# Mixed attention: every row maximum reduced by VectorE, no difference jobs, and a new deal of the jobs over the chunks

## What was changed

The difference jobs go: no key difference on GpSimd, no relu on ScalarE, no leap on VectorE. Each of the 48 cross blocks of a step is a plain job with a plain reduction, and the waits for ring slots are on VectorE's reads alone. The 64 jobs are dealt anew: two between the halves of the scores (`BEFORE`, as before), one ahead of the values (`BETWEEN`) and one behind them (`AFTER`). In 10 of the 15 chunks that have one, the job behind the values is a narrow one (at most 384 columns).

```diff
-        GROUPS = 2 * CH
-        SELF_TURN, CROSS_TURN, CROSS_SUMS, SELF_SUMS = 26, 1, 5, 22
-        SELF_PAIRS = [[("both", t, a) for a in range(2)] for t in range(2)]
-        SELF_PAIRS += [[("self", t, j, a) for a in range(2)] for t in range(2, TT) for j in range(2)]
-        LEAPT = [(t, 0) for t in range(TT)] + [(t, 1) for t in range(2)]
-        PLAIN = [(t, 1) for t in range(2, TT)]
-        RISE_PAIRS = [[("cross", 0, t, j, 1 - a), ("rise", t, j, a)] for t, j in LEAPT for a in (1, 0)]
-        LEAP_PAIRS = [[("leap", t, j, a) for a in range(2)] for t, j in LEAPT]
-        OTHER_PAIRS = [[("cross", n, t, j, a) for a in range(2)] for t, j in PLAIN for n in range(NB)]
-        OTHER_PAIRS += [[("tail", j, a) for a in range(2)] for j in range(2)]
-        table = dict(zip((6, 8, 12, 16, 20, 24), SELF_PAIRS))
-        table.update(zip((3, 7, 9, 11, 13, 15, 17, 19, 21, 23, 25, 27), RISE_PAIRS))
-        table.update(zip((10, 14, 18, 22, 26, 30), LEAP_PAIRS))
-        table.update(zip((0, 2, 4, 28, 29, 31, 32, 33), OTHER_PAIRS))
...
+        SELF_TURN, CROSS_TURN, CROSS_SUMS, SELF_SUMS = 13, 0, 2, 11
+        def pair(*job):
+            return [job + (a,) for a in range(2)]
+        def crossed(t, a):
+            return [("cross", 0, t, 0, 1 - a), ("cross", 2, t, 0, a)]
+        plain = [job for t in range(TT) for n in range(NB) for job in pair("cross", n, t, 1)]
+        BEFORE = {0: plain[0:2], 1: plain[2:4], 2: plain[4:6], 3: crossed(0, 1), 4: crossed(0, 0), 5: crossed(1, 1), 6: pair("both", 1),
+                  7: crossed(1, 0), 8: pair("self", 3, 0), 9: crossed(2, 1), 10: pair("self", 3, 1), 11: crossed(2, 0),
+                  12: crossed(3, 1), 13: crossed(3, 0), 14: plain[6:8], 15: plain[8:10], 16: plain[10:12]}
+        BETWEEN = {1: plain[12], 3: plain[13], 4: plain[14], 5: ("cross", 1, 0, 0, 1), 6: ("cross", 1, 0, 0, 0), 7: ("cross", 1, 1, 0, 1), 8: plain[15],
+                   9: ("cross", 1, 1, 0, 0), 10: plain[16], 11: ("cross", 1, 2, 0, 1), 12: plain[17], 13: ("cross", 1, 2, 0, 0), 14: ("cross", 1, 3, 0, 1),
+                   15: ("cross", 1, 3, 0, 0), 16: plain[18]}
+        AFTER = {1: plain[19], 3: plain[20], 4: plain[21], 5: ("both", 0, 0), 6: ("both", 0, 1), 7: ("self", 2, 0, 0), 8: ("self", 2, 0, 1),
+                 9: ("self", 2, 1, 0), 10: ("self", 2, 1, 1), 11: plain[22], 12: ("tail", 0, 0), 13: ("tail", 0, 1), 14: ("tail", 1, 0),
+                 15: plain[23], 16: ("tail", 1, 1)}
...
         for it in range(STEPS):
+            more = it + 1 < STEPS
+            for c in range(CH):
+                before[it, c] = [add(job, it + 1) for job in BEFORE[c] if more]
+                between[it, c] = [add(BETWEEN[c], it + 1)] if more and c in BETWEEN else []
+                after[it, c] = [add(AFTER[c], it + 1)] if more and c in AFTER else []
+                if c == CROSS_TURN:
+                    after[it, c].append(add(("turn", 1), it))
+                if c == CROSS_SUMS and it > 0:
+                    after[it, c].append(add(("sums", 1), it - 1))
+                if c == SELF_SUMS:
+                    after[it, c].append(add(("sums", 0), it))
+                if c == SELF_TURN and more:
+                    after[it, c].append(add(("turn", 0), it + 1))
...
-                nc.gpsimd.tensor_tensor(kd[at % 2][:, :, :], kc[k][:, :, 2 * S:3 * S].bitcast(F32), kc[k][:, :, S:2 * S].bitcast(F32),
-                                        ALU.subtract).then_inc(kd_set, 1)
...
-                    nc.vector.tensor_tensor_reduce(larger[:, :], pM[:, slot, :], rise[:, x % RISES, :], -1.0, FAR, ALU.add, ALU.min,
-                                                   part[k][:, c, 1:2]).then_inc(job_read, 1)
...
-                        nc.scalar.activation(rise[:, x % RISES, :], pM[:, number % RING, :], ACT.Relu).then_inc(risen, 1)
...
-                if number - RING in rises:
-                    pe.wait_ge(risen, rises[number - RING] + 1)
-                elif number >= RING:
-                    pe.wait_ge(job_read, reads[number - RING] + 1)
+                if number >= RING:
+                    pe.wait_ge(job_read, number - RING + 1)
...
                     scores(it, c, 0)
-                    for number in group_jobs[it, 2 * c]:
+                    for number in before[it, c]:
                         make(number)
                     scores(it, c, 1)
-                    for number in group_jobs[it, 2 * c + 1][:-1]:
+                    for number in between[it, c]:
                         make(number)
                     if c > 0:
                         values(it, c - 1)
                     elif it > 0:
                         values(it - 1, CH - 1)
-                    for number in group_jobs[it, 2 * c + 1][-1:]:
+                    for number in after[it, c]:
                         make(number)
```

More of the change, by code:

```diff
@@ L1092, in mixed_attention @@
         RING = 3
[L1093 to L1096, removed]
         pM = r.ps("d_pM", [P, RING, S])
@@ L1102, in mixed_attention @@
         job_done, job_read, comb, ks_set, kc_set = (r.sem(n) for n in ("d_job_done", "d_job_read", "d_comb", "d_ks_set", "d_kc_set"))
-        risen, kd_set = (r.sem(n) for n in ("d_risen", "d_kd_set"))
         st_done, exp_done, pv_done, y_ready, rec_done, mean_done, z_ready = (r.sem(n) for n in (
@@ L1127, in mixed_attention @@
-        jobs, group_jobs, reads, rises = [], {}, {}, {}
+        SELF_TURN, CROSS_TURN, CROSS_SUMS, SELF_SUMS = 13, 0, 2, 11
[7 more added lines that the diff above has]
+                  12: crossed(3, 1), 13: crossed(3, 0), 14: plain[6:8], 15: plain[8:10], 16: plain[10:12]}
@@ L1129, in add @@
+        jobs = []
+        before, between, after = {}, {}, {}
+        first, last_of = {}, {}
+        FAMILY = {"both": "self", "tail": "cross"}
         def add(job, at):
@@ L1132, in add @@
             jobs.append((job, at))
[L1133 to L1136, removed]
-            return number
-        opening = [add(job, 0) for pair in SELF_PAIRS for job in pair] + [add(("turn", 0), 0)]
-        opening += [add(("cross", n, t, j, a), 0) for j in range(2) for t in range(TT) for n in range(NB) for a in range(2)]
-        opening += [add(("tail", j, a), 0) for j in range(2) for a in range(2)]
+            family = FAMILY.get(job[0], job[0])
@@ new lines, in add @@
+            first.setdefault((family, at), number)
+            last_of[family, at] = number
+            return number
+        opening = [add(job, 0) for t in range(2) for job in pair("both", t)]
+        opening += [add(job, 0) for t in range(2, TT) for j in range(2) for job in pair("self", t, j)] + [add(("turn", 0), 0)]
+        opening += [add(job, 0) for j in range(2) for t in range(TT) for n in range(NB) for job in pair("cross", n, t, j)]
+        opening += [add(job, 0) for j in range(2) for job in pair("tail", j)]
@@ L1157, in mixed_attention @@
         closing = [add(("sums", 1), STEPS - 1)]
         place = {entry: n for n, entry in enumerate(jobs)}
[L1159 to L1168, removed]
         def chunk(c):
@@ L1207, in row @@
                 q, done = ((qs, self_row), (qc, cross_row))[which]
-                sp.wait_ge(job_read, reads[place[("turn", which), it]] + 1)
+                sp.wait_ge(job_read, place[("turn", which), it] + 1)
                 for a in range(2):
@@ L1236, in _ @@
                 nc.gpsimd.memset(kc[k][:, :, :].bitcast(F32), 1.0).then_inc(kc_set, 1)
[L1237 to L1242, removed]
-                nc.gpsimd.tensor_tensor(kd[at % 2][:, :, :], kc[k][:, :, 2 * S:3 * S].bitcast(F32), kc[k][:, :, S:2 * S].bitcast(F32),
-                                        ALU.subtract).then_inc(kd_set, 1)
-            difference(1)
             for it in range(STEPS):
                 k = it % K
-                if it + 2 < STEPS:
-                    difference(it + 2)
                 pool.wait_ge(mean_done, it + 1)
@@ L1261, in _ @@
                 nc.vector.memset(ks[k][:, :, :].bitcast(F32), 1.0).then_inc(ks_set, 1)
-            for k in range(1, K):
-                nc.vector.memset(part[k][:, :, NB - 1:NB], FAR).then_inc(ks_set, 1)
             def read(number):
@@ L1295, in read @@
                                             AX.X, ALU.max, negate=True).then_inc(job_read, 1)
-                    if j == 1 and a == 1:
-                        dve.wait_ge(job_read, reads[number] + 1)
+                    if number == last_of["cross", at]:
+                        dve.wait_ge(job_read, number + 1)
                         nc.vector.tensor_reduce(negm[k][:, SELF:2 * SELF], part[k][:, :, :], AX.X, ALU.min).then_inc(comb, 1)
[L1299 to L1302, removed]
                 elif kind == "turn":
@@ L1322, in _ @@
             for it in range(STEPS):
[L1323 to L1326, removed]
+                for c in range(CH):
+                    for number in before[it, c] + between[it, c] + after[it, c]:
+                        read(number)
             for number in closing:
```

(13 more changed lines are left out.)

## The program it belongs to

```python
att = jnp.einsum('bhqd,bhkd->bhqk', q, k) * scale
att = jnp.where(causal[None, None], att, -jnp.inf)
y = jnp.einsum('bhqk,bhkd->bhqd', jax.nn.softmax(att, axis=-1), v)
...
attc = jnp.einsum('bhqd,bhkd->bhqk', qc, kc) * scale
y = y + jnp.einsum('bhqk,bhkd->bhqd', jax.nn.softmax(attc, axis=-1), vc)
```

## Where the time went without the edit

| | |
|---|---|
| time, median of 3 (lowest to highest) | 3145.37 us (3139.06 to 3149.63) |
| the profiled execution: its own time, its span | 3172.04 us, 3170.3 us |
| mean granted TensorE clock, profiled | 0.925 |
| PE, PEld busy | 2848.7 us (90%), 1650.9 us (52%) |
| DVE, ACT, POOL busy | 2031.9 (64%), 1637.8 (52%), 678.0 us (21%) |
| d_pM jobs of the cross part, L1406 | x1164, 472 ns median |
| rise: L1400 on PE, L1356 on ACT | x372 each, 497 and 597 ns median |
| leap on DVE, L1289 | x372, 691 ns median |
| reduce of a cross block on DVE, L1283 | x792, 680 ns median |
| key difference on POOL, L1243 | x31, 2374 ns mean |

### Its profile

One profiled execution on the slowest core, in us unless ns is written; L12 is line 12 of the kernel. 1 busy time (PEld: TensorE's weight loads), 2 busy tenths in 40 slices (PEclk: granted clock), 3 DMA queues, 4 the chain that ended last, 5 costly groups with the idle time before them and its releaser, 6 DMA issues. The chain is left out here.

```text
span 3170.3 us, 50045 instructions
## 1 busy us (share of the span) xinstructions
PE 2848.7 (90%) x18338; PEld 1650.9 (52%) x18338; DVE 2031.9 (64%) x4420; ACT 1637.8 (52%) x2225; POOL 678.0 (21%) x729
## 2 busy tenths in 40 slices
PE   6979999997898878999999999999999999754497
PEld 5855555554665644444444444444444444343487
DVE  6757777776435436777776767767676776266453
ACT  1323333333222222888887878778787787510232
POOL 0027777776000001000000000000000000033232
PEclk8989999999999995999998989989898999866699
DMA  6864444443698886244234234334244242221143
GB/s 213 314 200 125 125 124 126 127 127 101 230 316 297 292 273 128 48 92 93 64 76 93 68 73 93 68 72 93 54 86 93 56 84 49 69 78 48 57 122 63
DMA packets 276613, 389.31 MB, mean 123 GB/s; under 512 B 50605, under 2 KB 166667, under 8 KB 272176
## 3 DMA queue, kind: packets, MB, share of 16 engines
q1 hardware_dynamic: 258544, 358.11, 41.9%
q0 software_dynamic: 8640, 11.58, 1.7%
q10 hardware_dynamic: 9216, 16.78, 1.4%
HBM read 225.33 MB, written 164.86 MB: 123 GB/s over the span
## 5 line engine op out<-in xcount | busy, mean ns | idle before, releaser
L1343 ACT ACTIVATE d_prob<-d_pS 128x1024 f32<-128x1024 f32 (+4 forms) x1088 | 984.4, 952 | 203.2 <-PE d_pS L1440 154.0
L1453 PE MATMUL d_pY<-d_prob,d_v 128*32 128x512 f32 (+4 forms) x4352 | 567.0, 594 | 0.6 <-ACT d_prob L1343 0.6
L1283 DVE TENSOR_REDUCE d_part<-d_pM 128x1 f32<-128x512 f32 x792 | 518.5, 682 | 72.0 <-PE d_pM L1406 72.0
L1435 PE MATMUL d_pS<-d_qc,d_kc 49*128 49x512 f32 (+1 forms) x1664 | 555.5, 466 | 2.3 <-ACT d_prob L1343 2.3
L1406 PE MATMUL d_pM<-d_kc,d_qc 48*128 48x512 f32 x1164 | 478.0, 470 | 12.9 <-DMA d_kc<-c1h 4.2
L697 ACT ACTIVATE b_prob<-b_pS 128x1024 f32<-128x1024 f32 (+3 forms) x256 | 180.0, 703 | 381.3 <-PE b_pS L754 381.3
L1289 DVE CUSTOM_DVE_ANT_0 d_larger<-d_pM,d_rise 128x512 f32<-128x512 f32 x372 | 257.0, 691 | 134.0 <-PE d_pM L1406 97.2
L1406 PEld LDWEIGHTS d_pM<-d_kc,d_qc 48*128 48x128 f32 x1164 | 220.2, 197 | 190.5 <-DVE d_part L1283 80.0
L1356 ACT ACTIVATE d_rise<-d_pM 128x512 f32<-128x512 f32 x372 | 223.2, 600 | 184.0 <-PE d_pM L1400 183.4
L664 DVE RECIPROCAL b_rec<-b_pY 128x128 f32<-128x128 f32 x256 | 240.9, 944 | 50.8 <-PE b_pY L773 50.8
L1435 PEld LDWEIGHTS d_pS<-d_qc,d_kc 49*128 49x128 f32 (+1 forms) x1664 | 249.7, 192 | 26.7 <-ACT d_prob L1343 14.6
(11 more groups left out here) (262 smaller groups left out, 4952.9 us busy)
## 6 DMA issues: line engine op xcount, KB each, us to landing
b_q<-q0h SPq DMA_DIRECT2D x128, 256.0 KB, 3.9
d_v<-v SPq DMA_DIRECT2D x32, 1024.0 KB
d_kc<-c1h SPq DMA_DIRECT2D x128, 200.2 KB, 7.1
v<-c_vx SPq DMA_DIRECT2D x32, 768.0 KB
q0h<-a_qh SPq DMA_DIRECT2D x16, 1024.0 KB, 4.6
q0l<-a_ql SPq DMA_DIRECT2D x16, 1024.0 KB, 7.5
b_q<-q0l SPq DMA_DIRECT2D x64, 256.0 KB, 4.2
z<-b_z ACTq DMA_DIRECT2D x64, 256.0 KB, 2.0
```

What stands on the lines that cost most here:

```text
L1283: nc.vector.tensor_reduce(part[k][:, c, n:n + 1], pM[:, slot, :], AX.X, ALU.max, negate=True).then_inc(job_read, 1)
L1343: nc.scalar.activation(prob[0:n, prob_slot(it, c), 2 * j:2 * j + 2, lo:S], pS[0:n, j, :, lo:S], ACT.Exp, scale=HW ** -0.5).then_inc(exp_do ...
L1435: last = nc.tensor.matmul(pS[0:n, j, a, lo:S], keys[k][half(a, PARTS + 1), j, b * P:b * P + n], qry[k][half(a, PARTS + 1), j, lo:S], start ...
L1453: last = nc.tensor.matmul(pY[32 * h:32 * h + 32, lo:S], v[k][0:n, c, 32 * h:32 * h + 32], prob[0:n, prob_slot(it, c), h, lo:S], start=j == ...
```

## Forecast, written ahead of the run

A ring-slot loop was taken to pace each chunk, moving from ScalarE to VectorE; 0.9 us off a step, 31 times, is 28 us, about 25 us after throttled stretches: 3120 us, range 3065 to 3175.

## Timing with the edit

Slower: a run takes 1.5% more time than it did.

The changed kernel took 3198.48 us (median of 4, 3196.91 to 3204.37); the kernel before, in the same set, 3147.5 us (3139.06 to 3179.83). The ratio is 1.0146 with a 95% interval of 1.0074 to 1.0219: slower by some 51 us, and the interval leaves out "no change" but not a change under 2%. Forecast was 3120 us.

A forecast was written before the change was run, and what follows sets the result against it.

The forecast's parts named there:

- a chunk is paced by a loop over a ring slot: Mixed attention: a job behind the last values is read before its slot is refilled; 2.61 us a chunk, loop moving to VectorE.
- VectorE's work grows from 33 to near 39 us a step: Mixed attention: 12 more VectorE reads a step, about 7 us less 1 to 3 us, staying below the 45.7 us step.
- ScalarE's share before: Middle of the mixed attention, kernel before: ScalarE busy 75 to 83%.
- The bump of two tail pairs in one chunk: Two tail pairs give 3.42 us between ScalarE's exps; dealt over four chunks, 0.9 us off a step, 31 times: 28 us.
- Nothing in the throttled stretches: No gain where TensorE's work alone fills the chunk at reduced clock; this leaves about 25 us of 28 us.
- The other way it could end: Wide jobs or sums behind values hold chunks near 2.75 us; step grows 0.9 us, 3172 us; slower overall given 0.31.

## Looking back

### Why the prediction was wrong

The change takes all row maxima of the mixed attention on VectorE and deals the jobs anew over 17 chunks. It was forecast to make the kernel some 25 us faster (3120 us); it made it 51 us slower (3198.48 against 3147.5 us, ratio 1.0146, interval 1.0074 to 1.0219).

**The main cause is TensorE's clock.** In the profiled execution of the changed kernel, 13 of 30 steps contain a stretch at 1.2 instead of 2.4 GHz and together take 83.6 us more than at full clock; in that of the kernel before, 7 steps and 46.6 us. That the clock falls more often comes from where the jobs were put: the new deal has eight 512-wide jobs of one matmul each in chunks 3 and 4, at the end of the causal part, where scores and values are narrow. VectorE reduced eleven in a row there, and TensorE issued 36 matmuls in 4 us where it had issued 53. The jobs that had stood there, the maxima of the first 256 queries of the causal part, are four matmuls each. With just these four jobs put back into the two chunks, and the same work in all, no step was long and the kernel took 3110.24 us, 88 us less than the changed one and 38 us less than the kernel before (3148.39 us in that comparison). With score matmuls repeated in chunks 3 to 5, so more work, it took 3135.09 us, again with no long step; with repetitions in chunks 8 to 11 instead, 3272.1 us and 15 long steps. With the old deal, and VectorE alone taking the maxima, the kernel took 3143.2 us (0.9982 of the kernel before) without a long step; with the four jobs moved out of those chunks it took 3262.89 us (1.0304 of the kernel before) with 11. So the place of the work, not the total of either engine, decides.

Step by step:

- *TensorE is nearly always busy, and a chunk is paced by a loop over a ring slot (a PSUM buffer that a job fills and another engine reads; 2.61 us before).* Right: the loop went over to VectorE and a chunk still took 2.60 us at full clock.
- *VectorE's work grows from 33 to near 39 us a step and stays under the step.* Right in kind: 89.02% of a window at full clock, or 40.4 us of 45.36. (ScalarE's share before, given as 75 to 83%, was 75 to 81% in the windows from 1900 to 2100 us; nothing was worked out from it.)
- *The bump of two tail pairs in one chunk goes, and a step shortens by 0.9 us.* Mis-sized. The bump, the time between two exps of ScalarE at the end of a step, went from 3.42 to 3.04 us (1390.52 less 1387.48), and a step from 45.66 to 45.36 us, 0.3 us. With VectorE alone at the old places a step took 46.21 us; so the new places gave 0.85 us, but VectorE's added reads cost 0.55, which I had not charged.
- *"Nothing in the throttled stretches", which cost a tenth of the gain.* This is the step that failed. It took the number of these stretches, in which TensorE runs at half speed, as given. They hang on the order of the work: 30 steps 0.3 us shorter gave back 9 us, six more long steps took 37 us.
- *The other way it could end: VectorE near 90% queues, each step grows by 0.9 us, 3172 us.* It ended on that side, but by another cause: no step at full clock grew. At the same share of VectorE, 89.23% of a window, the kernel with the four jobs put back took 3110.24 us.

Profiles account for 25 us of the 51 (3195.5 against 3170.3 us). The rest is that the profiled execution of the kernel before had more half-speed time than most: over 25 timed runs of it the time went from 3125.01 us at a mean granted clock of 0.943 to 3166.75 us at 0.928, the longer the lower. Without its 46.6 us the profiled one would have a span of 3124 us, an estimate near the low end of these. By that estimate the median execution before (3147.5 us, a span 1.7 us less) loses some 22 us to half speed. The changed kernel, which varies little (3196.91 to 3204.37 us at 0.912 to 0.914), loses some 61 us more, and with the 9 us of the shorter steps taken off that is near the 51 us measured.

The Trainium skill, "TensorE: Matmul & The Clock Gate", section "A second HAM failure mode: psum-queue depth-cycling", tells of a kernel that cycles through PSUM buffers and idles so briefly and so often between its groups of matmuls that the clock swings between its two levels. The traces here agree in part: waits of TensorE's weight loads for a ring slot in PSUM, of 0.15 to 0.42 us, came ahead of the falls. But such waits are not enough: the kernel with the four jobs put back has them in the same two chunks (0.41 and 0.20 us) and never fell in 30 steps.

What stays open is what tips the clock at that place. The kernel before issues 53 matmuls in the same 4 us, as do two kernels whose clock never fell, and yet lost 46.6 us in its profile. All steps of a kernel make the same matmuls, yet only some hold a fall: in the kernel before every fourth of the 30, in the changed one every third and three more. So something else that differs from step to step has a part in it (not the batch, which changes every fourth step in both). It is not the length of a step alone: at full clock a step takes 45.2, 45.84, 46.21 and 46.67 us in the four kernels without a fall, and 45.36, 45.66, 46.44 and 46.55 us in the four with falls. How much of the effect is the additional matmuls that the four jobs bring with them, and how much their shorter reads on VectorE (two of 0.38 instead of 0.61 us), was not separated; the repeated scores show that matmuls alone are enough.

### What to carry to other kernels

Before dealing work over a loop in which TensorE is the pace, look for the place where the main matmuls are narrow, and put the jobs with the most TensorE work for each read of the other engine there. When two deals differ in the clock, compare TensorE's matmuls at the place of the fall; the number of matmuls of one place says nothing of another. If the granted clock falls at one place of each step, compare steps at full clock with steps that hold a fall, separately: the one tells of the schedule, the other of the clock.

### What the runs showed of the hardware

TensorE's clock can fall to half though the engine is busy 3.90 of 4.00 us just ahead of it, and one fall costs several microseconds: ten of the 13 long steps of the changed kernel take 52.7 to 52.8 us and three take 48.5 us, instead of 45.36 us. In the old deal with the four `both` jobs moved out, three steps took 69.5 us: a granted clock of 0.68 over a window of 100 us is 64 us of it at half speed. Additional matmuls can make a kernel faster: with scores repeated at the place of the falls it took 3135.09 instead of 3198.48 us. VectorE reduces 512 columns from PSUM in 0.61 us back to back, against 0.68 us alone. And four kernels out of six tried had not one fall in 30 steps, at 89% load of VectorE in one of them; so a high load of VectorE does not make the clock fall by itself.
